# A fused token mixer on one core: the four transposes of a chunk move from the end of TensorE's slot to between its R and VO products, with a lead of five tiles in place of six

## The chip, the cores and the metric

The kernel runs on one core of a Trainium2 chip, and the metric is the device time of one execution in microseconds (us). It is written against the five engines directly: every engine has an instruction stream of its own, in program order, and the streams meet only at semaphores. The engines are called here as in the profile: PE (TensorE), ACT (ScalarE), DVE (VectorE), POOL (GpSimd) and SP, which only issues DMAs.

## What is computed

The input is `x`, 8 sequences of 2048 tokens with 512 features, in float32. Cut to what matters, the reference is:

```python
xn = (x - mean(x)) / sqrt(var(x) + 1e-5)            # over the features
prev[t] = sum over s < t of xn[s] * d**(t - 1 - s)   # d = exp(-exp(time_decay)), a scan along the sequence
v_in = xn * time_mix_v + prev * (1 - time_mix_v)     # r_in likewise, with time_mix_r
s = sigmoid(r_in @ Wr.T) * ((v_in @ Wv.T) @ Wo.T)
lscale, rscale = absmax(xn over features) / 127, absmax(rhs over rows) / 127
g = silu((round(xn / lscale) @ round(rhs / rscale)) * lscale * rscale)
out = x + s * g
```

## The kernel before

The 16384 tokens are 128 tiles of 128 tokens. Four tiles of one sequence are a group of 512 tokens. The scan and the two mixes run in a transposed layout, with features on the partitions and 512 tokens along the free axis; such a block (one of the four blocks of 128 features of one group) is a **chunk**. There are 128 chunks too, numbered as the tiles are: chunk 4m + c is feature block c of group m.

Each engine runs a **slot** for each tile, `slot(u, r)` with u from -1 to 127 and r = u modulo 16. Slots -1 and 0 are written out, slots 1 to 112 are a hardware loop over 16 slots, and the rest is written out. In slot u:

- PE (line 384) multiplies tile u+1. R is 12 matmuls into the PSUM bank `R_ps` (an fp32 product made of three f16 products for each of four feature blocks), VO is 12 more into `VO_ps`, and F is 4 matmuls of small integers into `F_ps`. Then come four transposes into one of the two banks `XT`, which make chunk u+6 (`turn_chunk`, line 298). The sets of chunks that R and VO read change every four tiles: only in slots with u modulo 4 = 3 does PE wait for `r_hi`, `r_lo`, `v_hi`, `v_lo` (line 364), block by block, the last of them chunk u+4.
- ACT (line 491) begins with the two scaled copies of chunk u+5 out of `XT` (`mix_x_r`, `mix_x_v`, lines 447 and 452), then a sigmoid for tile u (line 485), the integers of tile u+2 (line 468), the sigmoid of R for tile u+1, called `receptance` (line 489), which frees `R_ps`, then `r_hi` and `v_hi` of chunk u+5 (lines 457 and 463), the normalised tile u+9 (line 473) and the rounded rows of tile u+4 (line 480).
- DVE (line 713) takes F of tile u out of PSUM (`product_back`, line 686), the sums of tile u+13 (line 658), the scan of chunk u+5 (line 628), its two mixes (lines 636 and 644), moments, a row maximum, `v_lo` (line 650) and then `gate_v` (line 710), which empties `VO_ps` of tile u+1. In slots with u modulo 4 = 3 it ends with `row_scales` (lines 675 and 677), two instructions on a 128x4 tile.
- POOL (line 850) multiplies for tile u (lines 854 and 858), makes `r_lo` of chunk u+5 (line 828) and adds tile u into `x_sb` (line 863). In slots with u modulo 4 = 2 it ends with `row_factors` (lines 842 to 848), four instructions on 128x4 tiles.
- SP loads tile u+15, transposes the rounded rows of tile u+4 by DMA and stores tile u.

So PE waits, in slot u, for: `sr_done` before R (ACT's `receptance` of slot u-1), `p2_done` before VO (DVE's `gate_v` of slot u-1), `f1_done` and `q_done` before F, and `xn_done` and `scan_done` before the transposes. `wait(pe, sr_done, u + 1)` is counted from one, so it means the slot before. Each of these names a bank that another engine has to empty, or an operand that it has to write.

Before slot -1 there is a fill (lines 313 to 358 on PE), in which the weights are turned, combined and split; `of(t, ahead)` names the slot in which chunk or tile t is made, and the fill calls `turn_chunk` for chunks 0 to 4. The names `closing` and `ending` are the last two slots.

Of the kernel before, what the change touches and what calls it, by code (L numbers as in the profile page):

```python
# [33 lines left out]
P = 128  # L34
GT = 4
# [7 lines left out]
def mixer_kernel(nc, x, time_decay, mix_k, mix_v, mix_r, Wk, Wv, Wr, Wo, rhs, out):  # L43
# [13 lines left out]
    with ExitStack() as ctx:  # L57
        def sb(name, shape, dt=F32):
            return ctx.enter_context(nc.sbuf_tensor(name, shape, dt))

        def psum(name):
            return ctx.enter_context(nc.psum_tensor(name, [P, 512], F32))
# [6 lines left out]
        xn = sb("xn", [P, 2 * GT, H])  # L69
# [30 lines left out]
        ident = sb("ident", [P, P])  # L100
# [38 lines left out]
        XT_ps = [psum("XT0"), psum("XT1")]  # L139
# [28 lines left out]
        xn_done, amax_done, lscale_done, linv_done = sem("xn_done"), sem("amax_done"), sem("lscale_done"), sem("linv_done")  # L168
        y_done, q_done = sem("y_done"), sem("q_done")
        yT_done = [sem("yT_even"), sem("yT_odd")]  # L170
        xT_done, tmix_done, scan_done = sem("xT_done"), sem("tmix_done"), sem("scan_done")
# [22 lines left out]
        def of(n, ahead):  # L194

            return n - ahead, n - ahead

        def live(u, ahead):

            return not isinstance(u, int) or 0 <= u + ahead < NT  # L200
# [21 lines left out]
        def wait(eng, semaphore, value):  # L222

            if not isinstance(value, int) or value > 0:
                eng.wait_ge(semaphore, value)
# [56 lines left out]
        @block.tensor  # L282
        def _(pe):
            pe.wait_ge(ident_ready, 1)

            def turn(source, c, banks, turned):

                for o in range(HC):
                    last = pe.transpose(banks[c][:, o * P:(o + 1) * P], source[:, o, c * P:(c + 1) * P], ident[:, :])
                last.then_inc(turned, 1)  # L290

            def spread(bank, values):

                for c in range(HC):
                    last = pe.transpose(bank[:, c * P:(c + 1) * P], values[:, c:c + 1].to_broadcast([P, P]), ident[:, :])
                return last

            def turn_chunk(u, r):
                c = (r + 6) % GT
                g = ((r + 6) // GT) % 2  # L300
                wait(pe, xn_done, u + 6 - c + GT)
                wait(pe, scan_done, u + 5)
                for j in range(GT):
                    last = pe.transpose(XT_ps[r % 2][:, j * P:(j + 1) * P], xn[:, g * GT + j, c * P:(c + 1) * P], ident[:, :])  # L304
                last.then_inc(xT_done, 1)

            def multiply_wvo(c):
                for i in range(HC):
                    last = pe.matmul(wvo_banks[c][:, :], wv_in[:, i, c * P:(c + 1) * P], woT[:, i, :],
                                     start=(i == 0), stop=(i == HC - 1))  # L310
                last.then_inc(wvo_done, 1)

            def fill():
                pe.wait_ge(mix_loaded, 48)
                pe.transpose(F_ps[:, 0:3 * HC], mixrows[:, :], ident[0:3 * HC, 0:3 * HC]).then_inc(mix_turned, 1)
                pe.wait_ge(wo_loaded, 16)
                turn(wo_in, 0, wo_banks, wo_turned)
                turn(wo_in, 1, wo_banks, wo_turned)
                turn(wo_in, 2, wo_banks, wo_turned)
                turn_chunk(*of(0, 6))  # L320
                pe.wait_ge(mix_copied, 1)
                turn(wo_in, 3, wo_banks, wo_turned)
                turn_chunk(*of(1, 6))
                pe.wait_ge(wr_loaded, 16)
                pe.wait_ge(woT_ready, 2)
                turn(wr_in, 0, wr_banks, wr_turned)
                pe.wait_ge(woT_ready, HC)
                turn(wr_in, 1, wr_banks, wr_turned)
                turn_chunk(*of(2, 6))
                pe.wait_ge(sums_ready, 2)  # L330
                pe.wait_ge(maxima_ready, 1)
                spread(Y_ps, wmax).then_inc(bounds_spread, 1)
                pe.wait_ge(wv_loaded, 16)
                multiply_wvo(0)
                pe.wait_ge(wr_ready, 1)
                turn(wr_in, 2, wr_banks, wr_turned)
                pe.wait_ge(wr_ready, 2)
                turn(wr_in, 3, wr_banks, wr_turned)
                turn_chunk(*of(3, 6))
                pe.wait_ge(rhs_loaded, 16)  # L340
                pe.wait_ge(wr_ready, 3)
                turn(rhs_in, 0, rhs_banks, rhs_turned)
                pe.wait_ge(wr_ready, 4)
                turn(rhs_in, 1, rhs_banks, rhs_turned)
                pe.wait_ge(colmax_done, 1)
                turn(rhs_in, 2, rhs_banks, rhs_turned)
                pe.wait_ge(colmax_done, 2)
                turn(rhs_in, 3, rhs_banks, rhs_turned)
                pe.wait_ge(bounds_ready, 1)
                multiply_wvo(1)  # L350
                pe.wait_ge(colscale_ready, 1)
                spread(F_ps, colscale)
                spread(R_ps, colinv).then_inc(scales_spread, 1)
                pe.wait_ge(wvo_ready, 1)
                multiply_wvo(2)
                turn_chunk(*of(4, 6))
                pe.wait_ge(wvo_ready, 2)
                multiply_wvo(3)

            def fp32_product(bank, hi, lo, w_hi, w_lo, g, j, hi_done, lo_done, group_end, out=slice(0, H)):  # L360
                cols = slice(j * P, (j + 1) * P)
                for c in range(HC):
                    if j == 0:
                        wait(pe, hi_done, group_end - HC + c + 1)
                        wait(pe, lo_done, group_end - HC + c + 1)
                    pe.matmul(bank[:, out], hi[:, g, c, cols], w_hi[:, c, out], start=(c == 0), stop=False)  # L366
                    pe.matmul(bank[:, out], hi[:, g, c, cols], w_lo[:, c, out], start=False, stop=False)  # L367
                    last = pe.matmul(bank[:, out], lo[:, g, c, cols], w_hi[:, c, out], start=False, stop=(c == HC - 1))  # L368
                return last

            def int8_product(u, r):
                if isinstance(u, int) and u == -1:
                    pe.wait_ge(wq_ready, 1)
                    pe.wait_ge(rscale_ready, 1)
                wait(pe, q_done, u + 2)
                if not closing(u):
                    wait(pe, f1_done, u + 1)
                bank = XT_ps[0] if closing(u) else F_ps
                for c in range(HC):
                    last = pe.matmul(bank[:, :], qT[:, (r + 1) % GT, c * P:(c + 1) * P], wq[:, c, :],  # L380
                                     start=(c == 0), stop=(c == HC - 1))
                last.then_inc(F_done, 1)

            def slot(u, r):
                if live(u, 1):
                    j = (r + 1) % GT
                    g = ((r + 1) // GT) % 2
                    group_end = u + 1 - j + GT
                    if isinstance(u, int) and u == -1:
                        pe.wait_ge(wr_ready, HC)  # L390
                        pe.wait_ge(rinv_ready, 1)
                    if closing(u):
                        int8_product(u, r)
                    wait(pe, sr_done, u + 1)
                    fp32_product(R_ps, r_hi, r_lo, wr_hi, wr_lo, g, j, r_hi_done, r_lo_done, group_end).then_inc(R_done, 1)
                    if isinstance(u, int) and u == -1:
                        pe.wait_ge(wvo_ready, HC)
                    wait(pe, p2_done, u + 1)
                    if closing(u):
                        for h in range(2):  # L400
                            fp32_product(last_banks[h], v_hi, v_lo, wvo_hi, wvo_lo, g, j, v_hi_done, v_lo_done, group_end,
                                         slice(h * HALF, (h + 1) * HALF)).then_inc(VO_half, 1)
                    else:
                        fp32_product(VO_ps, v_hi, v_lo, wvo_hi, wvo_lo, g, j, v_hi_done, v_lo_done, group_end).then_inc(VO_done, 1)
                if live(u, 1) and not closing(u):
                    int8_product(u, r)
                if live(u, 6):
                    turn_chunk(u, r)

            fill()  # L410
            each_slot(pe, slot)


# [495 lines left out]
```

## Time and profile before

| what | value |
|---|---|
| median of 3 runs | 877.61 us (877.40 to 878.17) |
| the profiled execution, its own time | 878.28 us |
| its span | 876.5 us |
| PE busy | 851.3 us, 97% |
| DVE busy | 813.8 us, 93% |
| ACT busy | 716.3 us, 82% |
| POOL busy | 684.1 us, 78% |
| matmuls of 512 columns, start to start | about 0.216 us |

The span is what the profiler saw between the first and the last instruction; the execution's own time lies 1.8 us above it, for what comes before and after. Matmuls are pipelined: a 512-column matmul is listed with 0.38 us, but the next one starts 0.22 us after it, so durations on PE can't be added, and differences of start times can. On the other engines a successor also often starts slightly before the end that is listed for the instruction ahead of it. "[0.48 <-PE XT L304]" at the end of a row is idle time of that engine just before the instruction, and what ended it. A row with x4 is four instructions of one form that follow each other.

### The profile page before, as it was taken

How to read it: one execution, taken by the hardware profiler on the slowest of the kernel's cores; microseconds unless marked ns; L12 is line 12 of the kernel's file. 1: busy time of each engine (PE TensorE's matmuls, PEld its weight loads, DVE VectorE, ACT ScalarE, POOL GpSimd, SP SyncE). 2: the span in 40 equal slices, each digit the busy share in tenths (PEclk: the TensorE clock that was granted, in tenths of full speed). 3: DMA queues.
4: the chain of work that ended last, by engine and by line, in shares of the span. 5: the costliest groups of instructions: out<-in, count | busy, mean ns of one | idle time of the engine just before them, and what ended most of it. 6: DMA issues, size and time to landing. Idle time of an engine off the chain costs nothing.

```text
span 876.5 us, 14255 instructions
## 1 busy us (share of the span) xinstructions
PE 851.3 (97%) x4137; PEld 425.9 (49%) x4201; DVE 813.8 (93%) x1256; ACT 716.3 (82%) x1175; POOL 684.1 (78%) x652
## 2 busy tenths in 40 slices
PE   3899999999999999999999999999999999999998
PEld 2444454544544545445444454454544544545444
DVE  6999999999999999999999999999999999998863
ACT  6878888888888888888888888888888888888862
POOL 1578888778878778788777887877878877788785
PEclk9999999999999999999999999999999999999999
DMA  8213333333333333333333333333333333331222
GB/s 320 71 37 120 103 96 103 102 104 93 102 108 102 96 102 102 96 113 94 104 102 96 105 99 108 102 96 102 102 96 110 94 106 102 96 102 55 73 60 61
DMA packets 108799, 88.38 MB, mean 101 GB/s; under 512 B 73820, under 2 KB 74088, under 8 KB 108776
## 3 DMA queue, kind: packets, MB, share of 16 engines
q1 hardware_dynamic: 108776, 88.12, 34.6%
q8 instruction: 9, 0.15, 0.1%
q14 instruction: 14, 0.11, 0.0%
HBM read 37.75 MB, written 33.55 MB: 81 GB/s over the span
## 4 chain that ended last, share of the span: by engine, by line
PE 93%; issue 0%; DVE 0%; ACT 0%; DVEq 0%
PE VO_ps L366 13%; PE R_ps L368 13%; PE VO_ps L368 13%; PE R_ps L367 13%; PE VO_ps L367 13%; PE R_ps L366 13%; PE F_ps L380 12%; PE XT L304 6%; DVE x_sb L704 0%; DVE gate L701 0%; PE XT L380 0%; DVE gate L695 0%; ACT gate L489 0%; DVEq L694 0%; DVE bn L658 0%
## 5 line engine op out<-in xcount | busy, mean ns | idle before, releaser
L854 POOL TENSOR_TENSOR gate<-gate 128x512 f32<-128x512 f32 x127 | 161.3, 1270 | 132.9 <-ACT gate L485 132.7
L366 PE MATMUL VO_ps<-wvo_hi,v_hi 128*128 128x512 f16 x512 | 193.6, 378 | 0.7 <-DVE wvo_lo L605 0.7
L366 PE MATMUL R_ps<-wr_hi,r_hi 128*128 128x512 f16 x512 | 194.0, 379 | 0.0
L367 PE MATMUL R_ps<-wr_lo,r_hi 128*128 128x512 f16 x512 | 194.0, 379 | 0.0
L368 PE MATMUL R_ps<-wr_hi,r_lo 128*128 128x512 f16 x512 | 194.0, 379 | 0.0
L367 PE MATMUL VO_ps<-wvo_lo,v_hi 128*128 128x512 f16 x512 | 193.6, 378 | 0.0
L368 PE MATMUL VO_ps<-wvo_hi,v_lo 128*128 128x512 f16 x512 | 193.6, 378 | 0.0
L628 DVE TENSOR_TENSOR_SCAN state<-decay,state,XT 128x512 f32<-128x512 f32 x128 | 162.9, 1273 | 22.4 <-ACT W L452 19.9
L858 POOL TENSOR_TENSOR gate<-gate 128x512 f32<-128x512 f32 x127 | 162.0, 1276 | 18.2
L828 POOL TENSOR_TENSOR r_lo<-r,r_hi 128x512 f16<-128x512 f32 x128 | 148.8, 1162 | 19.6 <-ACT r_hi L457 19.6
L863 POOL TENSOR_TENSOR x_sb<-x_sb,gate 128x512 f32<-128x512 f32 x127 | 161.9, 1275 | 0.3
L380 PE MATMUL F_ps<-wq,qT 128*128 128x512 bf16 x444 | 116.6, 379 | 3.4
L457 ACT CAST r_hi<-r 128x512 f16<-128x512 f32 x128 | 79.1, 618 | 49.6 <-DVE r L636 40.1
L447 ACT ACTIVATE W<-XT,amix 128x512 f32<-128x512 f32 x128 | 84.3, 659 | 40.6 <-PE XT L304 40.2
L489 ACT ACTIVATE gate<-R_ps,wback 128x512 f32<-128x512 f32 x128 | 87.9, 687 | 25.2 <-PE R_ps L368 24.0
L710 DVE SCALAR_TENSOR_TENSOR gate<-VO_ps,wback,gate 128x512 f32<-128x512 f32 x127 | 94.3, 743 | 13.5 <-PE VO_ps L368 13.5
L636 DVE SCALAR_TENSOR_TENSOR r<-state,bmix,W 128x512 f32<-128x512 f32 x128 | 95.6, 747 | 11.5 <-DVE state L628 1.3
L473 ACT ACTIVATE xn<-x_sb,nmr,rstd 128x512 f32<-128x512 f32 x128 | 104.2, 816 | 1.7 <-POOL nmr L848 1.7
L485 ACT ACTIVATE gate<-gate 128x512 f32<-128x512 f32 x128 | 80.6, 630 | 22.3 <-DVE gate L686 22.2
L686 DVE SCALAR_TENSOR_TENSOR gate<-F_ps,lscale,rscale 128x512 f32<-128x512 f32 x127 | 94.0, 740 | 0.4
L644 DVE SCALAR_TENSOR_TENSOR Y_ps<-state,bmix,W 128x512 f32<-128x512 f32 x124 | 92.9, 749 | 0.0
L480 ACT ACTIVATE y<-xn,linv 128x512 int16<-128x512 f32 x128 | 90.9, 711 | 0.0
(122 smaller groups left out, 1199.4 us busy)
## 6 DMA issues: line engine op xcount, KB each, us to landing
x_sb<-in_L_attn_x_dram SPq DMA_DIRECT2D x128, 256.0 KB, 2.6
out_dram<-x_sb SPq DMA_DIRECT2D x127, 256.0 KB, 2.3
yT<-y SPq DMA_TRANSPOSE x128, 2.5
gate<-in_L_attn_Wo_dram SPq DMA_DIRECT2D x1, 1024.0 KB, 8.0
wv_in<-in_L_attn_Wv_dram SPq DMA_DIRECT2D x1, 1024.0 KB, 10.2
gate<-in_L_attn_Wr_dram SPq DMA_DIRECT2D x1, 1024.0 KB, 12.4
rhs_in<-in_L_ffn_rhs_dram SPq DMA_DIRECT2D x1, 1024.0 KB, 14.0
out_dram<-x_sb SPq DMA_DIRECT2D x2, 128.0 KB, 1.9
```

What stands on the lines that cost most here:

```text
L366: pe.matmul(bank[:, out], hi[:, g, c, cols], w_hi[:, c, out], start=(c == 0), stop=False)
L367: pe.matmul(bank[:, out], hi[:, g, c, cols], w_lo[:, c, out], start=False, stop=False)
L368: last = pe.matmul(bank[:, out], lo[:, g, c, cols], w_hi[:, c, out], start=False, stop=(c == HC - 1))
L380: last = pe.matmul(bank[:, :], qT[:, (r + 1) % GT, c * P:(c + 1) * P], wq[:, c, :], start=(c == 0), stop=(c == HC - 1))
L473: act.activation(xn[:, g * GT + j, :], x_sb[:, ring, :], ACT.Identity, bias=nmr[:, g, j:j + 1], scale=rstd[:, g, j:j + 1]).then_inc(xn_don ...
L628: dve.tensor_tensor_scan(state[:, c, k + 1:k + GTOK + 1], decay[:, c:c + 1].to_broadcast([P, GTOK]), XT_ps[p][:, :], state[:, c, k:k + 1], ...
L636: dve.scalar_tensor_tensor(out=r32[:, p, :], in0=state[:, c, k:k + GTOK], scalar=bmix[:, 1, c:c + 1], in1=tr_ps[:, :], op0=ALU.mult, op1=A ...
L710: dve.scalar_tensor_tensor(out=p2[:, (r + 1) % 2, :], in0=VO_ps[:, :], scalar=wback[:, 0:1], in1=sr[:, (r + 1) % 2, :], op0=ALU.mult, op1= ...
L828: pool.tensor_tensor(r_lo[:, g, c, :], r32[:, p, :], r_hi[:, g, c, :], ALU.subtract).then_inc(r_lo_done, 1)
L854: pool.tensor_tensor(sf[:, r % 2, :], sf[:, r % 2, :], f1[:, r % 2, :], ALU.mult).then_inc(silu_done, 1)
L858: pool.tensor_tensor(sf[:, r % 2, :], sf[:, r % 2, :], p2[:, r % 2, :], ALU.mult).then_inc(prod_done, 1)
L863: pool.tensor_tensor(x_sb[:, r % RING, :], x_sb[:, r % RING, :], sf[:, r % 2, :], ALU.add).then_inc(out_done, 1)
```

## The change

`turn_chunk` makes chunk u+5 in slot u, where it made chunk u+6. Its call moves from behind F to between R and VO. The two waits that stand in it ask for one count less, and the bank is named by the parity of the chunk, which keeps each chunk in the bank in which ACT and DVE look for it. The fill makes chunks 0 to 3 where it did; chunk 4 is no longer made in the fill but in slot -1. No other engine's stream is touched.

```diff
             def turn_chunk(u, r):
-                c = (r + 6) % GT
-                g = ((r + 6) // GT) % 2
-                wait(pe, xn_done, u + 6 - c + GT)
-                wait(pe, scan_done, u + 5)
+                c, p = (r + 5) % GT, (r + 5) % 2
+                g = ((r + 5) // GT) % 2
+                wait(pe, xn_done, u + 5 - c + GT)
+                wait(pe, scan_done, u + 4)
                 for j in range(GT):
-                    last = pe.transpose(XT_ps[r % 2][:, j * P:(j + 1) * P], xn[:, g * GT + j, c * P:(c + 1) * P], ident[:, :])
+                    last = pe.transpose(XT_ps[p][:, j * P:(j + 1) * P], xn[:, g * GT + j, c * P:(c + 1) * P], ident[:, :])
                 last.then_inc(xT_done, 1)
...
-                turn_chunk(*of(0, 6))
+                turn_chunk(*of(0, 5))
...
                 multiply_wvo(2)
-                turn_chunk(*of(4, 6))
                 pe.wait_ge(wvo_ready, 2)
                 multiply_wvo(3)
...
                     fp32_product(R_ps, r_hi, r_lo, wr_hi, wr_lo, g, j, r_hi_done, r_lo_done, group_end).then_inc(R_done, 1)
+                    if live(u, 5):
+                        turn_chunk(u, r)
                     if isinstance(u, int) and u == -1:
                         pe.wait_ge(wvo_ready, HC)
                     wait(pe, p2_done, u + 1)
...
                 if live(u, 1) and not closing(u):
                     int8_product(u, r)
-                if live(u, 6):
-                    turn_chunk(u, r)
```

The same edit of `of(t, 6)` to `of(t, 5)` stands at chunks 1, 2 and 3 of the fill. In the listings of each engine's order below, line numbers behind the edit are one lower in the changed kernel (365 for 366, 379 for 380).

PE at the border of two slots in the loop, before: the last matmuls of VO, then F, the transposes, and R of the next slot, which here is one with u modulo 4 = 3.

```order
L367 MATMUL VO_ps<-wvo_lo,v_hi 128x512
L368 MATMUL VO_ps<-wvo_hi,v_lo 128x512
L225 REGISTER_ALU
L380 MATMUL F_ps<-wq,qT 128x512 [waits f1_done,q_done]
L380 MATMUL F_ps<-wq,qT 128x512 x3
L225 REGISTER_ALU
L225 REGISTER_ALU [waits xn_done]
L304 MATMUL XT<-ident,xn 128x128 [waits scan_done]
L304 MATMUL XT<-ident,xn 128x128 x3
L225 REGISTER_ALU [waits sr_done]
L366 MATMUL R_ps<-wr_hi,r_hi 128x512 [waits r_lo_done,r_hi_done]
```

PE at the same border in the changed kernel.

```order
L366 MATMUL VO_ps<-wvo_lo,v_hi 128x512
L367 MATMUL VO_ps<-wvo_hi,v_lo 128x512
L225 REGISTER_ALU
L379 MATMUL F_ps<-wq,qT 128x512 [waits f1_done,q_done]
L379 MATMUL F_ps<-wq,qT 128x512 x3
L365 MATMUL R_ps<-wr_hi,r_hi 128x512 [waits r_lo_done,r_hi_done,sr_done]
```

R now follows F directly, with the same three waits as before.

PE between R and VO in the loop, before.

```order
L367 MATMUL R_ps<-wr_lo,r_hi 128x512
L368 MATMUL R_ps<-wr_hi,r_lo 128x512
L366 MATMUL VO_ps<-wvo_hi,v_hi 128x512 [waits p2_done]
L367 MATMUL VO_ps<-wvo_lo,v_hi 128x512
L368 MATMUL VO_ps<-wvo_hi,v_lo 128x512
```

PE between R and VO in the changed kernel.

```order
L366 MATMUL R_ps<-wr_lo,r_hi 128x512
L367 MATMUL R_ps<-wr_hi,r_lo 128x512
L225 REGISTER_ALU [waits xn_done]
L304 MATMUL XT<-ident,xn 128x128 [waits scan_done]
L304 MATMUL XT<-ident,xn 128x128 x3
L365 MATMUL VO_ps<-wvo_hi,v_hi 128x512 [waits p2_done]
L366 MATMUL VO_ps<-wvo_lo,v_hi 128x512
L367 MATMUL VO_ps<-wvo_hi,v_lo 128x512
```

The four transposes and their two waits stand here now, ahead of VO and its wait for `p2_done`.

## Rows read from the trace of the kernel before

**Rows 1.** The page: engines over the span, and the chain that ended last by engine

```profile
PE 851.3 (97%) x4137; PEld 425.9 (49%) x4201; DVE 813.8 (93%) x1256; ACT 716.3 (82%) x1175; POOL 684.1 (78%) x652
...
PE 93%; issue 0%; DVE 0%; ACT 0%; DVEq 0%
```

**Rows 2.** Waits from 60 to 860 us: who for whom, us in total, times, longest

```profile
POOL gate L854 <- ACT gate L485: 126.2, 95, 2.0
ACT W L447 <- PE XT L304: 38.9, 89, 1.2
...
ACT gate L489 <- PE R_ps L368: 22.0, 71, 0.7
DVE state L628 <- ACT W L452: 18.8, 43, 1.0
```

**Rows 3.** Timeline of PE, one slot (u modulo 4 = 2): start us, us, engine, line, operation

```profile
402.00 0.38 PE L366 MATMUL R_ps<-wr_hi,r_hi 128*128 128x512 f16 x1
...
403.95 0.38 PE L366 MATMUL R_ps<-wr_hi,r_hi 128*128 128x512 f16 x1
...
404.60 0.38 PE L366 MATMUL VO_ps<-wvo_hi,v_hi 128*128 128x512 f16 x1
...
407.19 1.03 PE L380 MATMUL F_ps<-wq,qT 128*128 128x512 bf16 x4
408.05 0.60 PE L304 MATMUL XT<-ident,xn 128*128 128x128 f32 x4
408.49 0.38 PE L366 MATMUL R_ps<-wr_hi,r_hi 128*128 128x512 f16 x1
```

**Rows 4.** Timeline of ACT: first copy of three slots, and one sigmoid of R

```profile
402.21 0.66 ACT L447 ACTIVATE W<-XT,amix 128x512 f32<-128x512 f32 x1 [0.16 <-PE XT L304]
...
408.69 0.66 ACT L447 ACTIVATE W<-XT,amix 128x512 f32<-128x512 f32 x1 [0.48 <-PE XT L304]
...
421.91 0.65 ACT L447 ACTIVATE W<-XT,amix 128x512 f32<-128x512 f32 x1
...
424.24 0.69 ACT L489 ACTIVATE gate<-R_ps,wback 128x512 f32<-128x512 f32 x1
```

**Rows 5.** Timeline around the first VO product, in slot -1

```profile
47.33 0.74 DVE L605 SCALAR_TENSOR_TENSOR wvo_lo<-Y_ps,wrow,wvo_hi 128x512 f16<-128x512 f32 x1
...
48.12 0.39 PE L366 MATMUL VO_ps<-wvo_hi,v_hi 128*128 128x512 f16 x1 [0.65 <-DVE wvo_lo L605]
```

**Rows 6.** Timeline of POOL, slots with u modulo 4 = 2 and 3

```profile
404.07 1.27 POOL L854 TENSOR_TENSOR gate<-gate 128x512 f32<-128x512 f32 x1 [1.19 <-ACT gate L485]
...
406.71 1.16 POOL L828 TENSOR_TENSOR r_lo<-r,r_hi 128x512 f16<-128x512 f32 x1
407.83 1.27 POOL L863 TENSOR_TENSOR x_sb<-x_sb,gate 128x512 f32<-128x512 f32 x1
...
410.87 1.27 POOL L854 TENSOR_TENSOR gate<-gate 128x512 f32<-128x512 f32 x1
...
414.64 1.26 POOL L863 TENSOR_TENSOR x_sb<-x_sb,gate 128x512 f32<-128x512 f32 x1
```

**Rows 7.** Timeline of DVE, slots with u modulo 4 = 3 and 0

```profile
409.96 1.28 DVE L628 TENSOR_TENSOR_SCAN state<-decay,state,XT 128x512 f32<-128x512 f32 x1 [0.36 <-ACT W L452]
...
414.67 1.26 DVE L675 TENSOR_SCALAR lscale<-amax 128x4 f32<-128x4 f32 x1
...
416.06 0.72 DVE L686 SCALAR_TENSOR_TENSOR gate<-F_ps,lscale,rscale 128x512 f32<-128x512 f32 x1
...
421.32 0.74 DVE L710 SCALAR_TENSOR_TENSOR gate<-VO_ps,wback,gate 128x512 f32<-128x512 f32 x1
```

**Rows 8.** Line 675: all its instructions (ns min/median/max), and the one of slot -1

```profile
L675 DVE TENSOR_SCALAR lscale<-amax x32: 144/1267/1281, 20.3 to 829.3; 128x4 f32<-128x4 f32 x32
...
53.27 0.16 DVE L675 TENSOR_SCALAR lscale<-amax 128x4 f32<-128x4 f32 x1
```

**Rows 9.** Windows 60:860 (PEclk is the granted clock), and transposes early in the fill

```profile
60.00:860.00 800.00, 796.73 (x3885) 395.61 (x3946) 754.96 (x1142) 669.33 (x1101) 648.82 (x611) 1.00 0.34 98
...
16.12 1.06 PE L304 MATMUL XT<-ident,xn 128*128 128x128 f32 x4
```

More of the change, by code:

```diff
@@ L319, in fill @@
                 turn(wo_in, 2, wo_banks, wo_turned)
-                turn_chunk(*of(0, 6))
+                turn_chunk(*of(0, 5))
                 pe.wait_ge(mix_copied, 1)
                 turn(wo_in, 3, wo_banks, wo_turned)
-                turn_chunk(*of(1, 6))
+                turn_chunk(*of(1, 5))
                 pe.wait_ge(wr_loaded, 16)
@@ L328, in fill @@
                 turn(wr_in, 1, wr_banks, wr_turned)
-                turn_chunk(*of(2, 6))
+                turn_chunk(*of(2, 5))
                 pe.wait_ge(sums_ready, 2)
@@ L338, in fill @@
                 turn(wr_in, 3, wr_banks, wr_turned)
-                turn_chunk(*of(3, 6))
+                turn_chunk(*of(3, 5))
                 pe.wait_ge(rhs_loaded, 16)
```

## The prediction

> **What bounds the kernel now.** I read the page first. PE is busy 97% of the span, and the chain that ended last runs over PE for 93% of it, with nothing else over 0% [rows 1]. Then the waits of the long middle: from 60 to 860 us no row names PE as the engine that waits. Others wait for PE or for each other: ACT's first copy waits 38.9 us in all for the transposes, ACT's sigmoid of R 22.0 us for R, DVE's scan 18.8 us for ACT's second copy [rows 2]. So every product of PE finds its banks emptied and its operands written, and a slot costs what PE's own instructions cost: from R to R it is 408.49 - 402.00 = 6.49 us, of which R takes 404.60 - 402.00 = 2.60, VO 2.59, F 0.86 and the transposes 408.49 - 408.05 = 0.44 [rows 3]. Nothing in this sum gets shorter when its parts are put in another order. The question is then only whether each wait of PE is still met in time, and for that the timelines of the four engines are read against each other.
>
> **The shift.** Four transposes are removed behind F and four are added behind R: 0.44 us less and 0.44 us more per slot, for all 128 chunks. What moves is when a chunk is ready relative to R. Let R of slot u start at 0. Before, ACT's first copy (call its start M) came at 408.69 - 408.49 = 0.20, since the transposes had run at the end of the slot ahead; M follows the first transpose by 408.69 - 408.05 = 0.64 [rows 3, 4]. In the changed kernel the transposes for the same copy start at 2.60, and M is at 3.24. ACT works in order, so everything behind the copies moves by 3.04 us; DVE's scan needs the second copy and POOL needs ACT's sigmoid, so from there on these engines move too. PE's own waits stay where they were in R and F, and the one of VO moves by 0.44. Four of these waits lie behind the shifted work.
>
> **1. R waits for `receptance` of the slot before.** From M to the sigmoid of R, with nothing waited for, is 424.24 - 421.91 = 2.33, and it takes 0.69 [rows 4]. A semaphore reaches a waiting PE in 0.05: `wvo_lo` ends at 48.07 and VO starts at 48.12 [rows 5]. So R may start again at 3.24 + 2.33 + 0.69 + 0.05 = 6.31, against 6.49. It fits, with 0.18 to spare, where there were 3 us.
>
> **2. R waits for `r_lo` in slots with u modulo 4 = 3.** The last block of R reads chunk u+4, made in the slot before, and starts 403.95 - 402.00 = 1.95 into R [rows 3]. From the R of that slot before: M at 3.24; POOL's first product 404.07 - 402.21 = 1.86 later; `r_lo` another 406.71 - 404.07 = 2.64 later; it takes 1.16, and 0.05 to PE [rows 4, 6]. Sum 8.95. PE asks at 6.49 + 1.95 = 8.44. PE stands **0.51 us**, in slots 3, 7, ..., 123, 31 times: **15.8 us**. Nothing hides it: VO, F and the next R are queued behind it in order. The transposes are queued behind it too, so M moves with it and the stall doesn't feed itself.
>
> **3. VO waits for `gate_v`.** DVE has little room: in slots with u modulo 4 = 3 it adds L675, 1.26 us for 512 numbers [rows 7], and only later recovers. Take such a slot, R at 0. With the stall above, the transposes start at 0.51 + 2.60 = 3.11 and M is 3.75. How long L675 holds DVE has to be chosen. Its median is 1267 ns and its least 144, and in slot -1, where POOL had nothing to do, it was 0.16 [rows 8]. At 414.67 it ran beside POOL's L863 of 414.64 and ended 0.03 behind that one's end [rows 6, 7]. I read it as held by L863. A page of the Trainium skill, "SBUF — State Buffer" (section "SBUF: two separate sides"), has a rule of that kind: GpSimd and certain VectorE instructions share a pair of ports, and whichever starts first keeps it for its whole instruction; the trace agrees, with 0.16 us alone and 1.26 beside L863. What counts is then where L863 ends. Before, POOL's four small instructions of the slot ahead made its first product late, at M + 2.18 (410.87 - 408.69); as slot 3 now begins with a stall, M is 0.51 later against them and the product starts at M + 1.86 again [rows 4, 6]. L863 then starts 407.83 - 404.07 = 3.76 later, at M + 5.62, not at M + 5.95 (414.64 - 408.69). `product_back` follows its start by 416.06 - 414.64 = 1.42, so it starts at M + 7.04, and `gate_v` of that slot 421.32 - 416.06 = 5.26 later and takes 0.74 [rows 6, 7]. With 0.05 to PE that is 3.75 + 7.04 + 5.26 + 0.74 + 0.05 = 16.84. PE asks for it in slot 1 of the four: 0.51 + 6.49 + 6.49 + 2.60 + 0.44 = 16.53. PE stands **0.31 us**, 30 times (slots 5 to 121; slot 1 follows the short L675): **9.3 us**. The two bounds: with L675 as long as before, `product_back` is at M + 7.37 and the stall is 0.64 (19.2 us); with L675 at 0.16 there is none. I take the value between, since it is the end of L863 that the rows tie it to.
>
> **4. The transposes wait for `xn` and a scan, F for `product_back`.** DVE's scan that frees the bank belongs to two slots back, and `product_back` has until F. The transposes and ACT's `xn` have moved by the same 3.04 us, so that wait keeps the room it had. The latest `product_back` is at 3.75 + 7.04 = 10.79 and takes 0.72; F asks at 0.51 + 6.49 + 2.60 + 0.44 + 2.59 = 12.63. I cost these at nothing. If their cover went, VO would wait behind the transposes, since it is queued behind them.
>
> **The fill and the end.** Chunk 4 is now made in slot -1 behind R, where PE stood 0.65 us for `wvo_lo` [rows 5]; its 0.44 us are hidden there and gone from the end of the slot: **-0.4 us**. It stood ahead of a wait for `wvo_ready` in the fill, so its leaving gives nothing there. The other four-chunk calls of the fill don't move. SP's stream is the same, and its DMAs are asked for 3 us later, long before they are needed.
>
> **The sum.** 15.8 + 9.3 - 0.4 = +24.7 us. The profiled execution took 878.28 us itself, which gives 903.0; the median of the runs is 0.7 lower, 877.61, which gives **902.3 us**, 2.8% slower. A measurement of this kernel can tell about 0.2% from no change.
>
> **The rivals.**
>
> - *L675 stays as long as it was* (POOL's delay is kept, so L863 ends where it did against DVE): the VO stall is 0.64, 30 x 0.33 = 9.9 us more, **912 us**. For it: 1267 ns is the median of all 32 [rows 8]. Against: POOL's L854 waits for ACT 95 times [rows 2], so it starts by M. Chance 0.17.
> - *Only the stall at `r_lo`* (L863 ends before L675 starts, or DVE gains a few tenths elsewhere, as it needs only 0.31): 877.6 + 15.8 - 0.4 = **893 us**. Chance 0.17.
> - *The loop over `receptance` doesn't fit.* The 0.18 to spare is small; a copy that starts 0.3 later than in rows 4 makes every slot 0.12 longer, 15 us on top, and 0.4 would be 27: **918 to 930 us**. For it: register instructions stand between ACT's operations. Against: the 2.33 is already the longer reading. Chance 0.07.
> - *Not slower.* It hangs on one place: `r_lo` has to reach PE 0.51 earlier than the rows say. POOL makes two products of 1.27 ahead of it; if the sigmoid of the slot reached POOL that much earlier against M, for instance because ACT's copies overlap more once their chunk comes late, the wait would be met, and DVE would have to gain 0.31 as well. Then only the fill counts: **877.2 us**, no measurable change. Against it: all intervals are between starts of the same two instructions, with no wait for PE between them. The sign turns only from there: 0.4 us earlier would still leave 31 x 0.11 = 3 us. Chance 0.05.
> - *PE's clock.* It was granted in full over the whole middle [rows 9], and PE had no idle time there. Now it has short ones. In the fill four transposes took 1.06 us [rows 9] where later ones take 0.60 [rows 3]; a slot at half the clock would be 6.49 longer, and one slot in ten would be 12 x 6.49 = 78 us: **980 us**. Against: after the 0.65 of slot -1 the next matmul keeps its 0.39 [rows 3, 5]. The Trainium skill, "TensorE: Matmul & The Clock Gate" (section "A second HAM failure mode: psum-queue depth-cycling"), says that frequent small idle gaps between groups of matmuls can make the clock fall back, which speaks against this change; no idle gap in the middle of this trace can test it. Chance 0.04.
>
> **How the numbers follow.** The forecast has 0.50, the others as given. The range holds the forecast and the first two rivals, with 2 us below 893 and 5 us above 912 for the errors of the intervals (0.05 us in either stall is 1.5 us): **891 to 917 us**, 0.84 and a little of the receptance case. Slower by over 0.2%: 0.95; within 0.2%: 0.04; faster: 0.01, since PE can gain no more than the 0.44 of the fill.
>
> **What the changed profile would show.** If right: PE appears among the waits with R waiting for POOL's `r_lo` about 31 times 0.5 us, and VO for DVE's `gate_v` about 30 times 0.3 us; M follows R by 3.2 us; L675 near 0.9; R to R over four slots 25.9 + 0.8 = 26.8 us; ACT waits for the transposes and no longer for R; the clock stays full. Wrong would be: a wait of R for ACT's sigmoid in most slots, waits of the transposes for `xn`, matmuls of 0.43 us start to start, or R to R at 6.49 throughout.

## The result, and the profile after

The changed kernel takes **907.04 us** (median of 5 runs, 906.92 to 907.35), against 877.73 for the kernel before beside it: a ratio of 1.0333, 95% interval 1.032 to 1.0346. That is 29.3 us more. The forecast was 902.3 us in a range of 891 to 917.

The page of the changed kernel has PE busy for a smaller share of a longer span, and a chain that no longer runs over PE alone. These lines answer to [rows 1]:

```profile
span 905.5 us, 14276 instructions
...
PE 861.9 (95%) x4137; PEld 422.4 (47%) x4201; DVE 806.1 (89%) x1256; ACT 709.3 (78%) x1175; POOL 685.3 (76%) x652
...
PE 7%; POOL 1%; DVE 1%; ACT 0%; issue 0%; DVEq 0%; POOLq 0%; ACTq 0%
```

The chain's shares sum to under a tenth of the span, so it was followed back only through the end of the execution; what it shows is that within that stretch it leaves PE for POOL, DVE and ACT. The numbers have to come from other views. First the waits from 60 to 860 us, beside [rows 2] (us in total, times, longest us):

```profile
ACT W L446 <- PE XT L304: 71.4, 91, 1.2
DVE state L627 <- ACT W L451: 57.0, 62, 1.7
PEld R_ps L365 <- issue: 27.4, 30, 0.9
PE R_ps L365 <- POOL r_lo L827: 13.5, 30, 0.5
PEld VO_ps L365 <- DVE gate L709: 12.0, 28, 0.4
PE VO_ps L365 <- DVE gate L709: 5.4, 28, 0.2
```

PE is now among those that wait, with exactly the two waits of the forecast: R for POOL's `r_lo`, VO for DVE's `gate_v`. ("PEld" is PE's weight loads, which wait with the matmul behind them.) The totals of this view are too small for the loss, because a matmul of 512 columns is listed with 0.38 us and 0.16 of that overlaps the next. Start times give the true size. PE, four slots in a row (u modulo 4 is 2, 3, 0, 1), beside [rows 3]:

```profile
414.11 0.38 PE L365 MATMUL R_ps<-wr_hi,r_hi 128*128 128x512 f16 x1
...
416.70 0.60 PE L304 MATMUL XT<-ident,xn 128*128 128x128 f32 x4
...
420.59 0.38 PE L365 MATMUL R_ps<-wr_hi,r_hi 128*128 128x512 f16 x1
...
421.89 0.38 PE L365 MATMUL R_ps<-wr_hi,r_hi 128*128 128x512 f16 x1
...
423.14 0.38 PE L365 MATMUL R_ps<-wr_hi,r_hi 128*128 128x512 f16 x1 [0.45 <-POOL r_lo L827]
...
436.75 0.60 PE L304 MATMUL XT<-ident,xn 128*128 128x128 f32 x4
...
437.54 0.39 PE L365 MATMUL VO_ps<-wvo_hi,v_hi 128*128 128x512 f16 x1 [0.19 <-DVE gate L709]
...
441.00 0.38 PE L365 MATMUL R_ps<-wr_hi,r_hi 128*128 128x512 f16 x1
```

From one block of R to the next it is 0.65 us; from 421.89 to 423.14 it is 1.25, so the `r_lo` stall is **0.60**. VO follows the transposes by 0.44; from 436.75 to 437.54 it is 0.79, so the `gate_v` stall is **0.35**. Four slots take 441.00 - 414.11 = 26.89 us, where they took 4 x 6.48 = 25.9. Read from R to R in every slot of the trace, the stall at R comes 31 times (slots 3 to 123), 18.8 us in all, and the one at VO 28 times (slots 5 to 113), 10.2 us in all. Together that is 29.0 us, the difference of the two spans (905.5 - 876.5). Slots 117 and 121 have no stall, since DVE has no new tile to sum from slot 115 on: from `product_back` to the next `gate_v` it then takes 4.69 us (834.96 to 839.65) and not 5.26.

The two producers, on POOL and DVE, in the same stretch:

```profile
421.85 1.15 POOL L827 TENSOR_TENSOR r_lo<-r,r_hi 128x512 f16<-128x512 f32 x1
...
426.29 1.27 POOL L853 TENSOR_TENSOR gate<-gate 128x512 f32<-128x512 f32 x1 [0.24 <-ACT gate L484]
...
430.04 1.28 POOL L862 TENSOR_TENSOR x_sb<-x_sb,gate 128x512 f32<-128x512 f32 x1
```

```profile
430.40 0.95 DVE L674 TENSOR_SCALAR lscale<-amax 128x4 f32<-128x4 f32 x1
...
431.48 0.72 DVE L685 SCALAR_TENSOR_TENSOR gate<-F_ps,lscale,rscale 128x512 f32<-128x512 f32 x1
...
436.74 0.74 DVE L709 SCALAR_TENSOR_TENSOR gate<-VO_ps,wback,gate 128x512 f32<-128x512 f32 x1
```

`r_lo` ends at 423.00 and R goes on at 423.14. DVE's L674 starts at 430.40 and ends at 431.35, 0.03 after POOL's L862 (431.32); its median over the kernel is 948 ns, where it was 1267 [rows 8]. `gate_v` ends at 437.48 and VO starts 0.06 later.

### The profile page after: what moved, and what is told of

It is laid out like the page before. It is cut to its first block and busy times, and to the rows that moved or that the text cites. A ratio compares the mean times of both kernels' runs of the same rounds, so it can differ in the third digit from the quotient of the medians.

```text
span 905.5 us, 14276 instructions
## 1 busy us (share of the span) xinstructions
PE 861.9 (95%) x4137; PEld 422.4 (47%) x4201; DVE 806.1 (89%) x1256; ACT 709.3 (78%) x1175; POOL 685.3 (76%) x652
## 5 line engine op out<-in xcount | busy, mean ns | idle before, releaser
L862 POOL TENSOR_TENSOR x_sb<-x_sb,gate 128x512 f32<-128x512 f32 x127 | 162.4, 1279 | 0.3
L484 ACT ACTIVATE gate<-gate 128x512 f32<-128x512 f32 x128 | 80.4, 628 | 13.3 <-DVE gate L685 10.7
## 6 DMA issues: line engine op xcount, KB each, us to landing
wv_in<-in_L_attn_Wv_dram SPq DMA_DIRECT2D x1, 1024.0 KB, 10.1
```

Source lines behind the costliest of these rows:

```text
L862: pool.tensor_tensor(x_sb[:, r % RING, :], x_sb[:, r % RING, :], sf[:, r % 2, :], ALU.add).then_inc(out_done, 1)
```

## The experiments

My theory: PE loses time at two waits and at nothing else, one because `r_lo` of the newest chunk comes too late for the last block of R, one because DVE comes out of its row scales too late for VO. Rivals: transposes in the middle of a slot cost something by themselves; DVE's load is behind both stalls; the loop over `receptance` is the limit. All ratios below are to the kernel before, run on the same chip (877.9 us).

**The wait for the low half, later.** Only the third matmul of a block reads it.

```diff
                     if j == 0:
                         wait(pe, hi_done, group_end - HC + c + 1)
-                        wait(pe, lo_done, group_end - HC + c + 1)
                     pe.matmul(bank[:, out], hi[:, g, c, cols], w_hi[:, c, out], start=(c == 0), stop=False)
                     pe.matmul(bank[:, out], hi[:, g, c, cols], w_lo[:, c, out], start=False, stop=False)
+                    if j == 0:
+                        wait(pe, lo_done, group_end - HC + c + 1)
                     last = pe.matmul(bank[:, out], lo[:, g, c, cols], w_hi[:, c, out], start=False, stop=(c == HC - 1))
```

> The changed kernel, with the wait for the low half of a block moved from ahead of the block's first matmul to ahead of its third, the only one that reads it. Theory (two waits, r_lo 0.60 us and gate_v 0.35 us per four tiles): r_lo is asked for 0.43 us later, so its stall falls from 0.60 to 0.17. But slot 3 then starts only 0.17 late, POOL's four small instructions again hold back its next product by 0.16, L863 ends that much later against DVE, the row scales last about 1.1 us and the gate_v stall grows to 0.51. Sum 31 x 0.17 + 30 x 0.51 = 21 us: 898 us. If the two stalls were independent: 31 x 0.17 + 30 x 0.35 = 16 us: 893 to 894 us. If r_lo were not what R waits for: no change, 907 us.

Measured: 897.58 us, ratio 1.0225 (1.021 to 1.0241), 9.5 us less than the changed kernel. The `r_lo` stall fell to 0.10 by the trace. The waits with R and VO on PE:

```profile
PEld VO_ps L364 <- DVE gate L710: 15.2, 27, 0.6
PEld R_ps L368 <- POOL r_lo L828: 12.6, 30, 0.4
PEld R_ps L364 <- ACT gate L489: 11.3, 29, 0.4
```

```profile
405.16 0.60 PE L304 MATMUL XT<-ident,xn 128*128 128x128 f32 x4
...
406.09 0.39 PE L364 MATMUL VO_ps<-wvo_hi,v_hi 128*128 128x512 f16 x1 [0.33 <-DVE gate L710]
...
425.34 1.17 DVE L675 TENSOR_SCALAR lscale<-amax 128x4 f32<-128x4 f32 x1
```

```profile
417.28 1.16 POOL L828 TENSOR_TENSOR r_lo<-r,r_hi 128x512 f16<-128x512 f32 x1
...
418.50 0.39 PE L368 MATMUL R_ps<-wr_hi,r_lo 128*128 128x512 f16 x1
```

VO now stands 0.93 - 0.44 = 0.49, and the first of DVE's row scales, which is L675 in this run, takes 1.17 us where it took 0.95. So the two stalls are coupled, in the way the expectation said: the first one had delayed ACT against POOL's small instructions and so shortened that instruction. In the slots with u modulo 4 = 3 POOL's first product starts 2.08 us after the first copy here (419.36 to 421.44), and 1.86 in the changed kernel (424.43 to 426.29).

A third wait has appeared as well, which neither the theory nor the expectation had: in 28 slots, those behind a slot with u modulo 4 = 0, R starts some 0.07 us late, held by ACT's `receptance`. ACT's sigmoid of the tile waits there for `product_back`, which the row scales hold up. Read from R to R in every slot, the stall at R fell from 18.8 to 3.1 us in all, the one at VO grew from 10.2 to 13.8 (27 times), and the new one costs 1.9. That leaves 10.2 us gained, which is the difference of the spans (905.5 - 895.3); the medians differ by 9.5.

The two rows on `r_lo` show one thing more. It ends at 418.44, and the matmul behind its wait starts 0.06 later, as quickly as VO starts behind DVE.

**The transposes 0.65 us earlier: inside R.** `fp32_product` gets an argument that calls `turn_chunk` ahead of a given block.

```diff
                 for c in range(HC):
+                    if before is not None and c == before[0]:
+                        turn_chunk(*before[1:])
...
-                    fp32_product(R_ps, r_hi, r_lo, wr_hi, wr_lo, g, j, r_hi_done, r_lo_done, group_end).then_inc(R_done, 1)
-                    if live(u, 5):
-                        turn_chunk(u, r)
+                    fp32_product(R_ps, r_hi, r_lo, wr_hi, wr_lo, g, j, r_hi_done, r_lo_done, group_end,
+                                 before=(3, u, r) if live(u, 5) else None).then_inc(R_done, 1)
```

> The changed kernel, with the transposes ahead of the last block of R and not behind it, 0.65 us earlier in the slot. Theory: everything behind ACT's copy comes 0.65 us earlier; r_lo is there at 8.39 after R and asked for at 6.49 + 2.39 = 8.88, no stall; gate_v is ready within 0.0 to 0.1 us of when VO asks. So 877.7 to 880 us. Rival (transposes between products of PE cost something by themselves, in the pipeline or in the weight loads): about 907 us, as the number of such places is the same.

Measured: 879.07 us, ratio 1.0014 (1.0005 to 1.0023). The transposes still stand in the middle of the slot, with a lead of five tiles, between matmuls that accumulate into another bank, and nearly all of the loss is gone. Place and lead as such cost nothing; their time does.

**1.3 us earlier.** The same with `before=(2, u, r)`.

> The transposes behind the second block of R, 1.3 us earlier than in the changed kernel (behind the third block measured 1.0014 of the kernel before). Theory: all waits of PE are now met with 0.6 us to spare, the time is PE's own work: 877.6 to 878.2 us, no measurable difference from before. If 1.2 us of the behind-the-third-block run had been a price of transposes within R, it stays: 879.1 us.

Measured: 877.80 us, ratio 0.9999 (0.999 to 1.0008). So the 1.2 us of the run before aren't a price of transposes within R. In the run before, with the transposes ahead of the last block, one row names what was left, and from R to R it comes to 1.0 us in all, at most 0.06 in any slot with u modulo 4 = 1. With two blocks the row is gone:

```profile
PEld VO_ps L367 <- DVE gate L710: 7.8, 21, 0.4
```

**0.65 us later: inside VO.** The call goes into VO, with `before=(1, u, r)`.

> The changed kernel, with the transposes behind the first block of VO, 0.65 us later in the slot. Theory: now the loop R, transposes, copies, sigmoid of R, R doesn't fit: 3.24 + 0.65 + 2.2 + 0.7 + 0.05 = 6.82 us against 6.49, and R waits for ACT in most slots; the r_lo stall grows to 0.9 and gate_v's to 0.8. Followed through four slots the period is about 29.0 us in place of 25.9: +94 us, 965 to 975 us, with PE waiting for ACT's sigmoid of R (absent in the changed kernel). Rival (each wait only grows by the 0.65 us, r_lo and gate_v once per four tiles each): 907 + 61 x 0.65 = 947 us, with no wait of R for ACT.

Measured: 1004.96 us, ratio 1.1449 (1.1431 to 1.1466). The sign and the new wait for ACT are as expected, the size isn't: 127 us more than before, where 87 to 97 were expected. Its waits on PE:

```profile
PEld VO_ps L367 <- DVE gate L710: 73.5, 80, 1.0
PEld R_ps L367 <- ACT gate L489: 70.3, 106, 0.7
```

VO waits for `gate_v` 80 times and not 30. The rows of PE, ACT and DVE show why:

```profile
415.27 0.39 PE L367 MATMUL VO_ps<-wvo_hi,v_hi 128*128 128x512 f16 x1 [0.42 <-DVE gate L710]
...
415.93 0.60 PE L304 MATMUL XT<-ident,xn 128*128 128x128 f32 x4
...
416.57 0.66 ACT L447 ACTIVATE W<-XT,amix 128x512 f32<-128x512 f32 x1 [1.41 <-PE XT L304]
...
417.84 1.28 DVE L628 TENSOR_TENSOR_SCAN state<-decay,state,XT 128x512 f32<-128x512 f32 x1 [0.32 <-ACT W L452]
...
421.88 0.74 DVE L710 SCALAR_TENSOR_TENSOR gate<-VO_ps,wback,gate 128x512 f32<-128x512 f32 x1
...
422.68 0.39 PE L367 MATMUL VO_ps<-wvo_hi,v_hi 128*128 128x512 f16 x1 [0.42 <-DVE gate L710]
```

VO starts at 415.27, the transposes 0.66 later, the copy 0.64, the scan 1.27, `gate_v` 4.04, and VO of the next slot may start 0.80 after that, at 422.68: a loop of 7.41 us, longer than the 6.82 of the one that I had followed. It closes only because the transposes stand *behind* VO's wait for `gate_v`; in the changed kernel they stand ahead of it. I had overlooked it. The slots of the whole trace agree: R to R takes 7.41 in three slots of four and 7.74 in the fourth, where `r_lo` is late too, and over slots 0 to 121 that is 124.4 us more than 6.48 each. The loop is read from these rows and wasn't cut by a run of its own.

**No row scales.** DVE's two instructions are left out of the slots, and constants stand for the scales of all but the first group; that part of the computation is missing. ACT's wait for these scales is reduced to that for the first group, as nothing counts it on any more; the changed kernel shows no wait of ACT there.

```diff
-                wait(act, linv_done, groups(u, r, 4) + 1)
+                wait(act, linv_done, 1)
...
+            dve.memset(lscale[:, 1:GS, :], 0.03)
+            dve.memset(linv[:, 1:GS, :], 30.0)
...
-                if live(u, 8):
-                    row_scales(u, r)
```

> The changed kernel without the row scales of the slots (two DVE instructions every four tiles, some 1.1 us together; the scales of all but the first group of each sequence ring are constants, so this part of the computation is left out). Theory: the gate_v stall goes (0.35 x 30 = 10.5 us), the r_lo stall stays at 0.60 x 31 = 18.6 us, since it doesn't run over DVE's row scales: 896 us. Rival (one stall is only the other one's consequence, or DVE's load is the cause of both): 878 us. Rival (DVE's load matters for neither): 907 us.

Measured: 896.90 us, ratio 1.0217 (1.0202 to 1.0233). The waits of PE over the same 800 us:

```profile
PE R_ps L365 <- POOL r_lo L827: 13.3, 30, 0.5
...
PEld VO_ps L365 <- DVE gate L711: 0.3, 1, 0.3
```

The stall at R is untouched (13.3 us listed, as 13.5 before the edit), the one at VO is gone, and 10.1 us with it.

**The same edit on the kernel before,** as a control.

> The kernel before, without the row scales of the slots (constants in place of the scales of all but the first group; that part is left out), as a control. Theory: with the transposes at the end of the slot the work of DVE has 3 us of cover, so 1.3 us less of it every four tiles gives nothing: 877.9 us. If DVE bounded the kernel before, it would be up to 41 us less (1.39 us x 30): 837 us.

Measured: 878.03 us, ratio 1.0000 (0.999 to 1.0009). DVE, 93% busy, was hidden there.

**Both edits on the changed kernel.** The late wait and no row scales.

> The changed kernel with both edits: the wait for a low half ahead of the third matmul of its block (measured alone 897.6 us, its r_lo stall 0.10 us by the trace) and no row scales in the slots (measured alone 896.9 us; left out as there). Theory of two separate waits: only 31 x 0.10 = 3 us are left: 880 to 882 us. If each edit alone only took what a common limit allowed (10 us each), both together: 887 us. If a third wait stood behind them: anything above 887.

Measured: 881.29 us, ratio 1.0039 (1.0025 to 1.0053): 3.4 us above the kernel before, where 31 x 0.10 = 3.1 were expected. No third wait is left, and the one of R for `receptance` went with the row scales.

**Place without lead.** The kernel before, with its `turn_chunk` (chunk u+6) called between R and VO and not behind F.

> Only one part of the change: the transposes between R and VO, but still with a lead of six tiles (chunk u+6 in slot u). Theory: ACT's copy is then never late, but in the slots where a new group begins the transposes ask for the four normalised tiles, the last of which ACT ends about 5.2 us after R starts; they ask at 2.60, so PE stands 2.6 to 2.7 us with VO behind it, 31 times: 877.9 + 83 = 955 to 965 us, with PE waiting for ACT's xn. Rival (the place in the middle costs as such): 907 us. Rival (only the lead of five tiles costs): 878 us.

Measured: 1023.27 us, ratio 1.1659 (1.1639 to 1.1678), with PE waiting for ACT's `xn` as expected, but some 63 us above the middle of what was expected. The windows and rows show why (PEclk, the granted clock, is the third number from the end; 1.00 is 2.4 GHz):

```profile
400.00:406.50 6.50, 6.45 (x32) 2.98 (x31) 6.05 (x10) 5.48 (x9) 4.91 (x5) 1.00 0.38 111
409.50:413.00 3.50, 3.50 (x11) 1.79 (x12) 0.00 (x0) 1.72 (x3) 2.58 (x5) 0.51 0.38 110
413.00:415.00 2.00, 2.00 (x11) 0.92 (x10) 0.49 (x1) 0.00 (x0) 0.00 (x0) 1.00 0.24 40
```

```profile
409.49 1.04 PE L304 MATMUL XT<-ident,xn 128*128 128x128 f32 x4 [2.94 <-ACT xn L473]
410.33 0.63 PE L366 MATMUL VO_ps<-wvo_hi,v_hi 128*128 128x512 f16 x1
410.76 0.63 PE L367 MATMUL VO_ps<-wvo_lo,v_hi 128*128 128x512 f16 x1
...
415.12 0.38 PE L366 MATMUL R_ps<-wr_hi,r_hi 128*128 128x512 f16 x1
```

PE sat idle for 2.94 us, and right after that its clock was granted at 0.51, the lower level of 1.2 GHz, with matmuls 0.43 apart and not 0.22; by 413 us it was back. From the transposes to the next R it took 5.63 us, where an undisturbed slot of this kernel takes 3.89. So each such stall costs 1.74 on top of itself. The slot whose R starts at 403.80 is 11.32 us long, 4.84 more than 6.48; that leaves 3.10 for the stall, where 2.6 to 2.7 were expected. Thirty such slots are the 145 us. Of the 63 us, some 52 are the clock (30 x 1.74) and some 13 the longer stall.

**Row scales ahead of `gate_v`.** DVE's `row_scales` and `gate_v` change places, to see what POOL does to L674.

> The changed kernel with DVE's row scales ahead of gate_v and not behind it. The first of the two instructions then starts 5.3 us after ACT's first copy, while POOL runs r_lo (to 5.66) and has L863 right behind. If DVE gets through when the POOL instruction that is running ends: it takes 0.35 us, the gate_v of slot 3 is 0.6 us later, which makes VO of the next slot wait about 0.4 in place of the 0.35 one slot later: 907 to 910 us. If it has to let the queued L863 pass as well: 1.6 us long, VO waits 1.3 us longer: about 945 us. If DVE's instruction isn't held by POOL at all, 0.16 us: 903 to 907 us.

Measured: 907.92 us, ratio 1.0342 (1.0325 to 1.036). The instruction on DVE, and POOL at that time:

```profile
402.62 0.38 DVE L674 TENSOR_SCALAR lscale<-amax 128x4 f32<-128x4 f32 x1
...
401.81 1.16 POOL L827 TENSOR_TENSOR r_lo<-r,r_hi 128x512 f16<-128x512 f32 x1
402.93 1.27 POOL L862 TENSOR_TENSOR x_sb<-x_sb,gate 128x512 f32<-128x512 f32 x1
```

It ends at 403.00, 0.03 after `r_lo` (402.97), and wasn't held through L862 as well. L862 for its part shows no delay: it starts 1.12 us after `r_lo` does, and 1.11 in the slots on either side (394.72 to 395.83, 408.29 to 409.40). The VO stall moved by a slot, as expected, so nothing was gained.

**`r_lo` ahead of a product on POOL.** `lower_r` becomes the second operation of POOL's slot.

```diff
+                if live(u, 5):
+                    lower_r(u, r)
                 if live(u, 0) and not ending(u):
                     wait(pool, p2_done, u + 1)
                     wait(pool, silu_done, u + 1)
                     pool.tensor_tensor(sf[:, r % 2, :], sf[:, r % 2, :], p2[:, r % 2, :], ALU.mult).then_inc(prod_done, 1)
-                if live(u, 5):
-                    lower_r(u, r)
```

> The changed kernel with POOL's r_lo as second instruction of its slot, ahead of the product L858. Theory: r_lo waits for ACT's r_hi and ends 0.43 us earlier; its stall falls from 0.60 to 0.17. L858 and L863 now run from 5.2 to 7.7 us after ACT's first copy, DVE asks for L675 at 6.0, in L858. If it gets through at the end of L858 (6.5), the row scales last 0.5 us, the gate_v stall goes: 31 x 0.17 = 5 us, 883 us. If it has to let L863 pass too (7.7), it lasts 1.7 us, the gate_v stall is about 1.2: 40 us, 918 us.

Measured: 885.43 us, ratio 1.0088 (1.0072 to 1.0103). No wait of VO is left, and one row of PE's weight loads stays; then DVE's instruction and POOL's in one group of four tiles:

```profile
PEld R_ps L365 <- issue: 16.1, 31, 0.5
```

```profile
420.42 0.60 DVE L674 TENSOR_SCALAR lscale<-amax 128x4 f32<-128x4 f32 x1
...
419.71 1.28 POOL L859 TENSOR_TENSOR gate<-gate 128x512 f32<-128x512 f32 x1
```

L674 ends at 421.02, 0.03 after POOL's L859 (420.99). The transposes of the slot with the stall stand 413.81 - 407.10 = 6.71 behind those of the slot ahead, 0.23 more than 6.48, and 31 times that is 7.1 of the 7.5 us that stay over the kernel before:

```profile
407.10 0.60 PE L304 MATMUL XT<-ident,xn 128*128 128x128 f32 x4
...
413.81 0.60 PE L304 MATMUL XT<-ident,xn 128*128 128x128 f32 x4
```

## Why the prediction was right, and where it was not

- *What bounds the kernel before*: right. PE's own work; taking 1.3 us from DVE every four tiles changes nothing there (ratio 1.0000).
- *The shift, 3.04 us*: right. The copy follows the transposes by 0.64 (416.70 to 417.34 on ACT) and stands 3.23 behind R. Moving the transposes 0.65 or 1.3 us earlier brings the time to 879.1 and 877.8 us.
- *1, the loop over `receptance`*: right that it fits, though the cover isn't the same in all slots. From the copy to the sigmoid of R it is 2.18 in most (417.34 to 419.52) and 2.37 in those with u modulo 4 = 0 (430.91 to 433.28), where ACT has waited for `product_back`; by 0.05 to PE that leaves 0.32 and 0.15 where 0.18 was forecast. A row scale longer by 0.22, in the run with the late wait, used the smaller one up. With the transposes 0.65 later none was left, and R waited for ACT 106 times.
- *2, the stall at `r_lo`*: right in mechanism, place and count; its size was the term that was off most, 0.60 us for 0.51, about 3 us in all. The intervals on ACT and POOL were as read (1.86 from the copy to POOL's first product, 417.34 to 419.20). What was short is the way to PE: 0.14 us from the end of POOL's instruction to the matmul, where a row of the fill had given 0.05. It isn't POOL that makes the difference: in the run with the late wait the same `r_lo` reached its matmul in 0.06. There only the wait for `r_lo` stands ahead of the matmul; in the changed kernel that for `r_hi` stands there too. That the second wait is the cause fits the two runs and isn't shown by itself.
- *3, the stall at `gate_v`*: right in mechanism, a little short in size, 0.35 for 0.31, and too high in count, 28 for 30, since DVE's load in the last slots is less than in the slot that was followed. The two misses partly cancel: 10.2 us for 9.3. The choice about L675 was right: its median is 948 ns where 0.9 was forecast, and in three different orders of the instructions it ended 0.03 us after the POOL instruction that was running. Had it been taken as 1.27, the forecast would have been 912. The rule of the Trainium skill, "SBUF — State Buffer" (section "SBUF: two separate sides"), that whichever starts first keeps the shared ports for its instruction, agrees with all three as far as DVE's instruction goes (0.95, 0.38 and 0.60 us). That POOL's next instruction then has to wait for DVE's doesn't show: no start of it is late.
- *4, the waits that keep their cover*: right. None of them appears among PE's waits.
- *The fill and the end, -0.4 us*: **wrong**. In the fill the transposes of chunk 4 had been hidden too, behind a wait for `wvo_ready`, as the text itself said. So the hidden ones stay one chunk's, and the exposed ones are chunks 5 to 127 in both kernels; the last of them just moves a slot later. The term is 0: slot -1 is 0.44 shorter (6.86 for 7.30 us), and slot 122 still has its transposes (6.48 us), where it had none before (6.04). What failed here is the term put at -0.4, in which the end of the kernel was left out. With it at 0 and the two stalls as measured, the sum is 29.0 us, against 29.3 in the medians and 29.0 in the spans. All three misses had one sign, and make most of the 4.7 us between 902.3 and 907.04.
- *The rivals*: that L675 keeps its length, and that only one stall appears, are ruled out by the trace; that R's loop limits, and that the clock falls, too. R's weight loads do wait for ACT in the list, 5.2 us in 29 times, but no matmul of R does; and the granted clock stayed at 1.00 with stalls of 0.35 and 0.60 us:

```profile
60.00:860.00 800.00, 777.91 (x3751) 378.10 (x3810) 730.41 (x1121) 645.08 (x1072) 628.41 (x593) 1.00 0.33 95
```

  "Not slower" would have needed `r_lo` 0.6 us earlier; 0.43 earlier, on POOL, gave 885.4 us. The clock did fall in another run, that with the lead of six tiles, after PE had been idle for 2.94 us.

No version that I ran is faster than the kernel before. With all waits met, PE's own instructions are the time.

## What to carry to other kernels

Before an instruction is moved on the engine that bounds a kernel, walk each wait of that engine as a loop: from the moved instruction through the other engines, in their own order, back to the wait, and compare with when the wait is reached; an engine that is 97% busy has no slack of its own, and whatever arrives late is lost in full. Note also which of its waits the moved instruction stands ahead of and which behind: putting the transposes 0.65 us later, behind VO's wait, cost another 98 us. And cost an instruction that is far too long for its size (1.26 us for 512 numbers) not by its median, but by what ran beside it.

## What the runs showed of the hardware

- A VectorE `tensor_scalar` of 128x4 elements on SBUF was held by whichever GpSimd instruction was running and ended 0.03 us after it in all three orders (0.38, 0.60 and 0.95 us long; 0.16 alone). It was not held through the next one as well, and that one started no later than in other slots. The 128x4 reciprocal behind it wasn't held: 0.18 us at 403.03, while GpSimd ran its instruction of 402.93.
- Two stalls on PE that looked separate shared a cause through POOL: shortening one by 0.50 us made the other 0.14 longer, and R late by 0.07 once more.
- After 2.94 us of idle time PE's clock was granted at 0.51 (1.2 GHz) from 409.5 to 413 us, at a cost of 1.74 us per stall; with stalls of 0.60 us it stayed at 1.00.
- A waiting matmul started 0.06 us after the end of the instruction it waited for, behind VectorE (437.48 to 437.54) and behind GpSimd (418.44 to 418.50) alike. It was 0.14 behind GpSimd's `r_lo` (423.00 to 423.14) where the waits for `r_hi` and `r_lo` both stood ahead of the matmul.
